# Head sums in chunks of eight masks with both halves of the rows in turn, two mask steps moved to ScalarE, and the early moments moved to ScalarE's accumulator

**Profiler page.** The page is one execution under the profiler, slowest core; times in us unless marked ns, Lnnn a source line. Parts: engine busy times, 40 slices in busy tenths (PEclk is TensorE's granted clock), DMA queues, the critical chain, the costliest instruction groups (busy, mean ns, idle before and its releaser), DMA issues.

```text
span 392.7 us, 14038 instructions; the slowest of 8 cores (388.2 to 392.7 us)
## 1 busy us (share of the span) xinstructions
PE 368.4 (94%) x6131; PEld 304.6 (78%) x6131; DVE 327.9 (84%) x659; ACT 293.0 (75%) x374; POOL 40.7 (10%) x58
## 2 busy tenths in 40 slices
PE   6999878999999999999999999899996999999992
PEld 5667455677668767776686678799996999999992
DVE  1679939786986897879888976999999999999785
ACT  3567555678577766797897896899999799797143
POOL 0400200010111010101110211011001001000022
PEclk9999999999999999999999999999997999999999
DMA  7989999799697794796987655155205303200014
GB/s 202 315 171 255 213 243 191 165 216 208 148 280 192 162 268 139 182 290 172 255 195 132 146 92 103 46 110 86 70 5 96 65 11 32 30 5 3 5 52 167
DMA packets 49015, 56.15 MB, mean 143 GB/s; under 512 B 35949, under 2 KB 38202, under 8 KB 48570
## 3 DMA queue, kind: packets, MB, share of 16 engines
q1 hardware_dynamic: 48378, 53.66, 57.5%
q0 software_dynamic: 576, 1.60, 4.2%
HBM read 43.12 MB, written 2.14 MB: 115 GB/s over the span
## 4 chain that ended last, share of the span: by engine, by line
PE 54%; ACT 13%; DVE 11%; issue 6%; DMA 5%; SPq 1%; POOL 1%; POOLq 0%; DVEq 0%; ACTq 0%
PE acc L1224 17%; PE e_ps L399 15%; ACT masks L1318 9%; PE out_ps L453 5%; PE out_ps L445 5%; PE out_ps L446 5%; DMA adj_in<-adj 3%; PE pT_ps L431 2%; DMA pT_lo<-probs 2%; PE x_ps L474 2%; PE y_ps L382 2%; ACT probs L604 1%; DVE values L1486 1%; SPq L258 1%; PE x_ps L464 1%
## 5 line engine op out<-in xcount | busy, mean ns | idle before, releaser
L1224 PE MATMUL acc<-v,masks 128*128 128x65 f16 x4096 | 131.4, 194 | 3.6 <-DVE masks L1428 3.0
L1224 PEld LDWEIGHTS acc<-v,masks 128*128 128x128 fp8e4 x4096 | 130.5, 98 | 4.2 <-DVE masks L1428 3.3
L1318 ACT ACTIVATE masks<-probs,d_huge 128x2048 fp8e4<-128x2048 f32 (+1 forms) x58 | 98.8, 1785 | 5.2 <-PE acc L1224 5.2
L445 PE MATMUL out_ps<-h_hi,pT_hi 128*128 128x257 f16 x256 | 59.8, 274 | 0.9 <-ACT gat L620 0.9
L446 PE MATMUL out_ps<-h_lo,pT_hi 128*128 128x256 f16 x256 | 59.5, 273 | 0.0
L399 PE MATMUL e_ps<-xT_hi,y_hi 128*128 128x512 f16 x128 | 48.5, 379 | 1.0 <-DVE bankmax L781 0.9
L399 PE MATMUL e_ps<-xT_hi,y_lo 128*128 128x512 f16 x128 | 48.5, 379 | 0.0
L399 PE MATMUL e_ps<-xT_lo,y_hi 128*128 128x512 f16 x128 | 48.5, 379 | 0.0
L612 ACT ACTIVATE pT_hi<-pT_ps 128x512 f16<-128x512 f16 x64 | 38.0, 594 | 9.1 <-PE pT_ps L431 9.0
L781 DVE CUSTOM_DVE_ANT_0 probs<-e_ps,edge_bias 128x512 f32<-128x512 f32 x64 | 43.4, 682 | 0.4 <-PE e_ps L399 0.3
L1426 DVE SCALAR_TENSOR_TENSOR masks<-masks,adjT 128x1024 int32<-128x1024 int32 (+1 forms) x40 | 40.3, 1007 | 1.1 <-ACT masks L1318 0.9
(11 more groups left out here) (152 smaller groups left out, 533.1 us busy)
## 6 DMA issues: line engine op xcount, KB each, us to landing
adj_in<-adj SPq DMA_DIRECT2D x32, 512.0 KB, 6.0
adjT_in<-adj_turned SPq DMA_DIRECT2D x32, 512.0 KB, 6.6
probs<-s_rows SPq DMA_DIRECT2D x24, 128.0 KB, 3.1
probs<-xT SPq DMA_DIRECT2D x4, 512.0 KB, 8.9
x_all<-x SPq DMA_DIRECT2D x4, 512.0 KB, 12.1
out<-x_all SPq DMA_DIRECT2D x16, 128.0 KB, 2.0
v<-values POOLq DMA_DIRECT2D x12, 130.0 KB, 3.4
q<-w SPq DMA_DIRECT2D x1, 512.0 KB, 4.9
```

Source lines behind the costliest of these rows:

```text
L445: nc.tensor.matmul(out_ps[:, 0:C + 1], w_hi, h3_hi[:, j, :], start=(j == 0), stop=False)
L1224: ins = nc.tensor.matmul(into, weights, v[:, h % 2, l, j, m], start=(first and unit == m == l == 0), stop=True, skip_group_check=True)
L1318: nc.scalar.activation(mask_bytes[:, slot(NT * h + j), 0, cols, j % 2], s_row, ACT.Relu, bias=d_huge[:, h, j:j + 1], scale=HUGE, saturate= ...
```

**Timings so far.**

- time, median of 3 runs: 394.37 us (392.06 to 395.23)
- profiled execution: 394.58 us; span of the slowest core 392.7 us
- spans of the 8 cores: 388.2 to 392.7 us
- granted clock of the cores: 0.985 to 0.992
- busy over the span: PE 94%, PEld 78%, DVE 84%, ACT 75%, POOL 10%
- mask sums (L1224), PE busy: 131.4 us
- TensorE's wait for cut masks (L1428): 3.0 us
- ScalarE's wait for mask slots (L1318): 5.2 us

**Computes.**

```python
# layer 0: dense graph attention, then residual and layer norm (not touched by the change)
x = _layernorm(x + _L0_gnn_ref(x, adj, W1, W2, W3))
# layer 1: B, N, C = 8, 2048, 256; H, D = 4, 64
q = (x @ W).reshape(B, N, H, D)
e = (q @ a_src)[:, :, None, :] + (q @ a_dst)[:, None, :, :]
e = jnp.where(e >= 0, e, 0.2 * e)
e = jnp.where((adj > 0)[None, :, :, None], e, NEG_INF)
attn = softmax(e, axis=2)
h = jnp.einsum('bijh,bjhd->bihd', attn, q)
x = _layernorm(x + elu(h.reshape(B, N, H * D)))
```

**Patch.** TensorE's order: from head 1 on, the 16 masks of a head are taken in two chunks of eight; both halves of the rows use the first chunk, then both use the second. In the last head the first half alternates with group 0 of the second half, and groups 1 and 2 follow. Masks 37 and 53 leave OWN_STEPS, so ScalarE makes their steps. The positions of VectorE's and ScalarE's other work are set anew. The moments of the first 192 columns leave VectorE's bn_stats: ScalarE computes each tile's mean with an Identity activation that accumulates, then the sum of squared deviations with a Square activation that accumulates; GpSimd writes the count once, and bn_aggr takes the record of nine numbers. The stores of the high parts wait for fewer masks between their pieces.

```diff
--- before.py
+++ after.py
@@ -1024,6 +1024,7 @@
     RING = 20
 
     SHARED = 10
+    LAST = H - 1
 
     PARTS = ((slice(0, 6), slice(0, 2), 3), (slice(6, 8), slice(2, 3), 2))
     SPREAD = S_PARTS[1][1]
@@ -1056,8 +1057,10 @@
         sums = sb("sums", [P, HALF, 2, E], F32)
         mixed = sb("mixed", [P, HALF, D], F32)
         grown = sb("grown", [P, HALF, D], F32)
+        scaled_unused = s_all[:, (LAST + 1) % 2].bitcast(F16)[:, 0:NT * (C - D)].rearrange("p (t c) -> p t c", t=NT)
+        squares_unused = values[:].rearrange("p t m e -> p (t m e)").bitcast(F16)[:, 0:NT * (C - D)].rearrange("p (t c) -> p t c", t=NT)
         rden = sb("hrden", [P, HALF], F32)
-        stats = sb("hstats", [P, NT, 2, 6], F32)
+        stats = sb("hstats", [P, NT, 9], F32)
         meanvar = sb("hmeanvar", [P, NT, 2], F32)
         vareps = sb("hvareps", [P, NT], F32)
         rstd = sb("hrstd", [P, NT], F32)
@@ -1114,6 +1117,8 @@
         exp_full = sem("exp_full")
         grown_added = sem("grown_added")
         added_full = sem("added_full")
+        counts_full = sem("counts_full")
+        early_means_full = sem("early_means_full")
         early_stats_full = sem("early_stats_full")
         stats_full = sem("hstats_full")
         meanvar_full = sem("hmeanvar_full")
@@ -1124,9 +1129,7 @@
         last_full = sem("last_full")
         out_stored = sem("out_stored")
 
-        LAST = H - 1
-
-        OWN_STEPS = (5, 10, 21, 27, 37, 53)
+        OWN_STEPS = (5, 10, 21, 27)
 
         GROUPS = (slice(0, 3), slice(3, 6), slice(6, 8))
         FIRST = (slice(0, 3), slice(3, 9), slice(9, NT))
@@ -1135,14 +1138,15 @@
         PIECES += [(2 * LAST + 1, tiles) for tiles in GROUPS]
         WHOLE = 2 * H - 1
 
-        TAKEN_AT = (13, 30, 35, 44, 51, 58)
-        MIXED_AT = (15, 33, 42, 50, 57)
-        GROWN_AT = (19, 36, 45, 53, 60)
-        ADDED_AT = (31, 39, 48, 55, 62)
-
-
-        WEIGHED_AT, LOW_AT = (3, 28, 44), (17, 36, 52)
+        TAKEN_AT = (13, 23, 36, 39, 51, 56)
+        MIXED_AT = (15, 26, 38, 47, 55)
+        GROWN_AT = (19, 30, 42, 50, 58)
+        ADDED_AT = (24, 34, 45, 53, 60)
+
+
+        WEIGHED_AT, LOW_AT = (3, 30, 46), (17, 35, 53)
         S_PIECES, V_PIECES = 8, 4
+        CHUNKS = (slice(0, HALF), slice(HALF, NT))
 
         def owned(n):
 
@@ -1248,9 +1252,9 @@
                         for t in range(HALF):
                             sum_tile(0, j, t, j == 0, False, (l,))
 
-            def sum_half(h, half):
+            def sum_half(h, half, chunk):
                 p = 2 * h + half
-                for j in range(FIRST[0].stop if p == 0 else 0, NT):
+                for j in range(chunk.start, chunk.stop):
                     n = NT * h + j
                     if half == 0:
                         wait_values(h, j)
@@ -1271,14 +1275,13 @@
                         elif half == 1 and t == NT - 1 and j < NT - 1:
                             ins.then_inc(mask_used, 1)
 
-            def sum_groups():
-                h = LAST
-                for g, tiles in enumerate(GROUPS):
-                    if g != 1:
-                        pe.wait_ge(combined_full, 2 * (WHOLE - 2) + g // 2 + 1)
-                    for j in range(NT):
-                        for t in range(HALF + tiles.start, HALF + tiles.stop):
-                            ins = sum_tile(h, j, t, j == 0, j == NT - 1)
+            def sum_group(g, chunk):
+                if chunk.start == 0 and g != 1:
+                    pe.wait_ge(combined_full, 2 * (WHOLE - 2) + g // 2 + 1)
+                for j in range(chunk.start, chunk.stop):
+                    for t in range(HALF + GROUPS[g].start, HALF + GROUPS[g].stop):
+                        ins = sum_tile(LAST, j, t, j == 0, j == NT - 1)
+                if chunk.stop == NT:
                     ins.then_inc(acc_made, 1)
 
             pe.wait_ge(d_top_part, 1)
@@ -1295,15 +1298,20 @@
                                 ).then_inc(s_turned, 1)
             keep_warm(30)
             sum_first()
-            for h in range(H):
-                sum_half(h, 0)
-                if h == 0:
-                    pe.wait_ge(s_turned_full, 1)
-                    pe.wait_ge(s_head_full, 1)
-                    pe.wait_ge(s_sum_full, 1)
-                if h < LAST:
-                    sum_half(h, 1)
-            sum_groups()
+            sum_half(0, 0, slice(FIRST[0].stop, NT))
+            pe.wait_ge(s_turned_full, 1)
+            pe.wait_ge(s_head_full, 1)
+            pe.wait_ge(s_sum_full, 1)
+            sum_half(0, 1, slice(0, NT))
+            for h in range(1, LAST):
+                for chunk in CHUNKS:
+                    for half in range(2):
+                        sum_half(h, half, chunk)
+            for chunk in CHUNKS:
+                sum_half(LAST, 0, chunk)
+                sum_group(0, chunk)
+            for g in (1, 2):
+                sum_group(g, slice(0, NT))
 
         def wait_slot(engine, n):
 
@@ -1355,6 +1363,20 @@
             def first_high_part(group):
                 act.wait_ge(values_full, 1 + group)
                 nc.scalar.activation(v[:, 0, 0, FIRST[group]], values[:, FIRST[group]], ACT.Copy).then_inc(v_hi_full, 1)
+
+            def early_moments(tiles):
+
+                act.wait_ge(added_full, 2 * LAST - 1 + (tiles.start >= HALF))
+                act.wait_ge(v_lo_full, LAST + len(FIRST))
+                act.wait_ge(step_full, NT * (LAST - 1) - owned(NT * LAST) + owned(NT))
+                act.wait_ge(own_step_full, owned(NT * LAST))
+                for t in range(tiles.start, tiles.stop):
+                    nc.scalar.activation(scaled_unused[:, t], x_all[:, t, 0:LAST * D], ACT.Identity, scale=1.0 / (LAST * D),
+                                         accum_out=stats[:, t, 1:2]).then_inc(early_means_full, 1)
+                for t in range(tiles.start, tiles.stop):
+                    act.wait_ge(early_means_full, t + 1)
+                    nc.scalar.activation(squares_unused[:, t], x_all[:, t, 0:LAST * D], ACT.Square, scale=-1.0,
+                                         bias=stats[:, t, 1:2], accum_out=stats[:, t, 2:3]).then_inc(early_stats_full, 1)
 
             act.wait_ge(d_less_full, 1)
             nc.scalar.activation(factor[:, :, 0, :], d_less[:], ACT.Exp)
@@ -1382,11 +1404,15 @@
                     whole_step(n)
                 if n in GROWN_AT:
                     grow(GROWN_AT.index(n))
+            early_moments(slice(0, 4))
             grow(WHOLE - 2)
+            early_moments(slice(4, HALF))
+            early_moments(slice(HALF, HALF + 2))
             grow(WHOLE - 1)
+            early_moments(slice(HALF + 2, HALF + 5))
+            early_moments(slice(HALF + 5, NT))
+            grow(WHOLE)
             for t in range(HALF):
-                if t == HALF // 2:
-                    grow(WHOLE)
                 normalise(t, 0)
             for g in range(1, len(GROUPS)):
                 grow(WHOLE + g)
@@ -1407,11 +1433,12 @@
                 for piece in range(V_PIECES):
                     parts = slice(piece * P // V_PIECES, (piece + 1) * P // V_PIECES)
                     if h == 1:
-                        pool.wait_ge(far_mask_full, (WEIGHED_AT[0] + 1) // 2 + piece)
+                        pool.wait_ge(far_mask_full, (WEIGHED_AT[0] + 1) // 2 + piece // 2)
                     else:
-                        pool.wait_ge(mask_full, (WEIGHED_AT[h - 1] + 1 - NT) // 2 + piece)
+                        pool.wait_ge(mask_full, (WEIGHED_AT[h - 1] + 1 - NT) // 2 + piece // 2)
                     nc.gpsimd.dma_start(v[parts, h % 2, 0], values[parts]).then_inc(v_hi_landed, 16)
 
+            nc.gpsimd.memset(stats[:, :, 0:1], float(LAST * D)).then_inc(counts_full, 1)
             for h in range(1, H):
                 high_part(h)
             invert_deviation(0, slice(0, HALF))
@@ -1547,23 +1574,18 @@
                 nc.vector.scalar_tensor_tensor(out=x_all[:, tiles, cols], in0=mixed[:, own], scalar=0.0,
                                                in1=x_all[:, tiles, cols], op0=ALU.max, op1=ALU.add).then_inc(added_full, 1)
 
-            def early_moments(tiles):
-
-                dve.wait_ge(added_full, 2 * LAST - 1 + tiles.start // HALF)
-                for t in range(tiles.start, tiles.stop):
-                    nc.vector.bn_stats(stats[:, t, 0, :], x_all[:, t, 0:LAST * D]).then_inc(early_stats_full, 1)
-
             def moments(k):
                 h, own, tiles = of_piece(k)
                 dve.wait_ge(added_full, k + 1)
                 for t in range(tiles.start, tiles.stop):
-                    nc.vector.bn_stats(stats[:, t, 1, :], x_all[:, t, LAST * D:C]).then_inc(stats_full, 1)
+                    nc.vector.bn_stats(stats[:, t, 3:9], x_all[:, t, LAST * D:C]).then_inc(stats_full, 1)
 
             def mean_variance(tiles):
+                dve.wait_ge(counts_full, 1)
                 dve.wait_ge(early_stats_full, tiles.stop)
                 for t in range(tiles.start, tiles.stop):
```

(9 more changed lines are left out.)

**Outcome.** Run time stayed within half a per cent, down by 0.31%.

| | before | after |
|---|---|---|
| time, median | 394.0 us | 392.77 us |
| ratio to before | | 0.9969, interval 0.9954 to 0.9983 |
| span of the slowest core in the profiled execution | 392.7 us | 390.6 us |
| spans of the 8 cores | 388.2 to 392.7 us | 382.2 to 390.6 us |
| stretch from the first to the last mask matmul, mean of 8 cores | 133.06 us | 130.48 us |

The kernel is faster by 0.3%, 1.2 us by the ratio. The two traces account for it: the stretch of mask matmuls is shorter by 2.58 us on the mean of the cores, and the tail is longer by 1.14 us on every core alike (to 0.1 us), which leaves 1.44 us. One execution a kernel does not fix the time closer than that: the mask matmuls also start 1.6 us sooner in the trace after (248.2 against 249.8 us on the mean), in a part of the program that the change does not touch.

The account below looks back on a forecast made before the run. The prediction took the head stage to be bound by TensorE, with VectorE right behind; 5.9 us won minus 2.3 us given back in the tail made 3.6 us gained, so 390.8 us, range 387.5 to 395.0.

Parts of the forecast that it names:

- Step 1: Head stage, 290 to 310 us: TensorE's wait for head 1's last masks and its lower clock cost 198 matmuls, 5.9 us.
- Step 2: Head stage: the new order asks for head 1's masks 8 to 15 about 8 us later, so the whole 5.9 us goes.
- Step 3: Tail: gives back 2.3 us, about 1 us from VectorE's later group chains and 1.3 us from exponentials and normalisations waiting on ScalarE.
- Step 4: Tail: VectorE loses 16 early moments of 346 ns, but little counts; last sums are read 0.2 us after TensorE's end.
- The way to the other side: Tail: accumulating activations take 0.65 us each, ScalarE reaches group 0's exponential near 380 us; time about 396 us; slower: chance 0.14.

**Why the forecast had the right sign and three times the gain.**

The forecast was 390.8 us, 3.6 us below the kernel before: 5.9 us won from a wait for masks, 2.3 us given back in the tail (from TensorE's last mask matmul to the end). Measured were 392.77 us against 394.0 us, 1.2 us or 0.3% (ratio 0.9969, interval 0.9954 to 0.9983). The sign owes something to luck. The gain was booked 1.6 us too high and 1.9 us of pauses were not foreseen, together nearly the whole forecast gain; what kept it above zero is that the tail gave back 1.2 us less than forecast.

**The main cause.** The new order on TensorE ended its wait for the last masks of head 1, 2.77 us of waiting per core, and with it the fall of the granted clock that four of the eight cores had there. With the old order alone put back into the changed kernel the wait was 3.67 us per core, the stretch from the first to the last mask matmul grew from 130.48 to 135.18 us, and the time rose to 1.0047 of before. The new order alone in the kernel before was not run. Most of what was won was given back at two places: in new pauses of TensorE of 1.84 us per core (0.34 us before), and in a tail 1.14 us longer.

**Step 1, the wait for masks is worth 5.9 us: right in mechanism, too large in size.** That was read from one core, the slowest, by its 198 missing matmuls. It holds for half of the cores. On cores 0, 2, 5 and 7 the clock fell during or right behind the wait, and they lost 4.6 to 6.4 us between 290 and 310 us, 5.7 us on the mean; on the other four it stayed at 1.00 and they lost about 3.0 us (matmuls missing against 172 in 5 us). The mean is 4.3 us. The rows of two cores of the kernel before over the same stretch show the difference (last columns: granted clock, DMA share, GB/s):

```profile
core 0: us, PE busy (x) PEld busy (x) DVE busy (x) ACT busy (x) POOL busy (x), PEclk, DMA share, GB/s
290.00:300.00 10.00, 7.03 (x166) 6.75 (x163) 9.90 (x12) 10.00 (x6) 1.48 (x3) 0.75 0.47 74
...
core 1: us, PE busy (x) PEld busy (x) DVE busy (x) ACT busy (x) POOL busy (x), PEclk, DMA share, GB/s
290.00:300.00 10.00, 7.49 (x243) 7.25 (x240) 9.90 (x13) 10.00 (x6) 1.47 (x3) 1.00 0.46 74
```

They waited 2.97 and 2.51 us in all, and core 0 has 77 matmuls fewer. The longer wait stands for some 15 of them; the rest goes with its mean granted clock of 0.75, halfway between the two levels of 1.2 and 2.4 GHz.

**Step 2, with the wait gone TensorE runs through: wrong, and the step that cost most.** The changed kernel misses 88 matmuls per core at 260 to 275 and 300 to 315 us, where before missed 23 in the first of these stretches and waited for masks in part of the second; the 65 more are about 1.9 us. They went in pauses of up to 2.02 us at fixed places of the program where no semaphore is due (and on one core in the lower clock behind such a pause). The pauses come with the stores that make the high parts of the values (four of 130 KB per head). When ScalarE made the high parts of heads 1 and 2 with a copy and these stores fell away, no core paused in either stretch, and the stretch of mask matmuls fell from 130.48 to 129.03 us. Before, head 2's stores ran across TensorE's wait for masks, and no core paused between 290 and 320 us. Now no wait stands beside them, and the eight cores pause for 4.4 us there. That the wait had hidden them is the likely reading and was not tested by itself.

Going from stores one by one to stores in pairs is not the cause: pairing head 1's in the kernel before added about 1 us over all cores and no time. Spacing them again in the changed kernel left 3.6 us of pauses before 280 us in place of 9.4 us, but a kernel with the same stores in pairs and an edit in the tail alone had 3.2 us.

The pause is a block of instructions that comes late. Blocks of 16 KB come over a queue of kind instruction, one every 3.8 us where nothing disturbs them, for 128 matmuls and their weight loads. On the five cores that paused for 1.2 to 2.0 us near 266 us, the block came 5.7 to 6.1 us behind the one before, with the stores' packets in between, and TensorE went on 2.4 to 2.8 us behind its start. With the stores of heads 1 and 2 gone, the block near 263 us came on time. How the stores delay the block is not shown.

The Trainium skill, "Runtime: NRT & Kernel Launch", section "Instruction fetch mechanics", says that the sequencer fetches its next block of 16 KiB by its own DMA queue while it executes the current one. This case agrees: the profile's page has 48 packets and 0.79 MB on the queue of kind instruction, about 16 KB a packet, and the packets start while TensorE is busy. The section calls the cost of a block's edge "mostly hidden". It was so at most edges here, but not at those whose block came late, with up to 2.02 us for one.

**Step 3, the tail gives back 2.3 us: half right.** It gave back 1.14 us. The 1.3 us for group 1's exponential behind eight normalisations was right: VectorE stood idle for 1.36 us there, and with that exponential placed behind six of them the tail went from 8.47 to 7.53 us, so 0.94 us of the wait reached the end. The other 1 us, VectorE's chains pushed back because the last head's first half ends 13 us ahead of TensorE's end and not 16, all but vanished. The sums of the last half's first group were read 6.5 us ahead of TensorE's last mask matmul and not 7.2 us, 0.7 us late. But the chain to group 1's sums took 3.6 us (375.67 to 379.25 us) and not 4.1 us (378.18 to 382.30 us before), and by then VectorE was less than 0.2 us late. ScalarE's 32 activations took 347 and 439 ns and not the estimated 500 ns; one following another started just as far apart, so the accumulator's read of 187 ns ran beside the next one.

**Step 4, moving the moments off VectorE counts for little: not tested in the kernel before, and wrong with the new order.** With the moments back on VectorE (and the exponential of group 0 behind four normalisations again) the tail was 12.0 us and the time 1.0073 of before, 4.1 us above the changed kernel's by the ratios. By the rows, VectorE read group 0's sums 2.5 us later behind the moments, and the exponential's place cost 1.9 us more, of which 1.0 us came back in the next group. So with the new order the moments on VectorE would not count for little. A kernel with the moments on VectorE and that exponential left where the change has it was not run.

**The way to the other side** was an accumulating activation of 0.65 us, with ScalarE late for group 0 at 380 us. It did not come: with the read, one tile took 0.35 us for the mean and 0.44 us for the squares, and group 0's exponential ran at 377.12 us.

**What to carry to other kernels.**

Before a stall of one core is booked as a gain, look at the same stretch on every core: here the slowest core's 5.9 us stood for a mean of 4.3 us, because the clock had fallen on half of them only. Ask also what runs beside the engine once it no longer waits; transfers that fell into a wait came with no pause, and such transfers beside a full instruction stream cost 1.5 us here, with the next block of instructions held up. A pause with no releaser is worth a look at the instruction queue's packets just ahead of it. When an order of work brings the last long piece closer to the end, the queue of the helping engine decides the tail: one 0.35 us exponential behind two normalisations too many was worth 0.9 us.

**What the runs showed of the hardware that was not expected.**

- TensorE pauses at fixed places of the program with no semaphore due, for 0.2 to 2.02 us, when stores of 130 KB run beside it. With the stores of heads 1 and 2 gone there was no pause from 255 to 280 us or from 300 to 320 us on any of eight cores. Four pauses of 0.16 to 0.25 us at 284 to 287 us stayed, with no such store beside them.
- Every such pause in the eight traces ends 2.2 to 3.3 us behind the start of a 16 KB packet of the instruction queue. Undisturbed, these packets start 3.8 us apart; ahead of the pauses of 1.2 to 2.0 us they started 5.7 to 6.1 us apart.
- Behind one such pause of 2.02 us the granted clock fell: on that core it was 0.90 from 270 to 280 us, between the two levels, with 306 matmuls against 337. Other cores paused for 1.75 and 1.49 us in the same place, and theirs was 1.00.
- ScalarE's accumulator read is an instruction of its own of 187 ns, but activations of 347 ns that were followed by it started 0.35 us apart, so it added nothing that the timeline shows.
